# One shift per row, factored twice in eight runs of fifteen rows, in place of a double recurrence over eight shifts

## The diff under test

In place of eight shifts per row, one shift per row (partition) is factored, twice. The last bisection also notes whether a try at either edge of the interval hit the wanted count, and the first shift is set from that. `factors` cuts the 120 rows into eight runs of fifteen, multiplies up the three-term products of all runs from both ends together, for two starting vectors each (32 values per partition and operation), then carries the ratio from run to run, and forms the pivots as ratios of products. A first `twisted` with one refinement gives a corrected eigenvalue; it is kept if it lies within reach of the interval's part that the count of negative pivots points to, otherwise that part's middle is taken. A second `factors` and a `twisted` with three refinements give the result. The leaf of 15 rows keeps `round_whole`, and its bisection gets the longer end as well.

```diff
-REFINE, LEAF_REFINE = 3, 2
+REFINE, LEAF_REFINE = (1, 3), 2
+RUN = 15
+RUNS = N // RUN
...
         Qs = sb("Qs", P, N * TRIED_MOST)
-        Qu = sb("Qu", P, N * TRIED_LAST)
-        Qc = sb("Qc", P, N * TRIED_LAST)
+        Qu = sb("Qu", P, LEAF * TRIED_LAST)
+        Qc = sb("Qc", P, LEAF * TRIED_LAST)
+        DD = sb("DD", P, 2, N)
+        NE = sb("NE", P, 2, N)
+        ZZ = sb("ZZ", P, RUN + 2, 2 * RUNS, 2)
+        zt = sb("zt", P, 2 * RUNS, 2)
+        zs_ = sb("zs_", P, 2, 2 * RUNS, 2)
+        edge = sb("edge", P, 2, TRIED)
+        RR = sb("RR", P, 2, RUNS)
+        ry = sb("ry", P, 2, 2, 2)
+        rr = sb("rr", P, 2)
+        PP = sb("PP", P, RUN + 1, 2 * RUNS)
+        rP = sb("rP", P, RUN + 1, 2 * RUNS)
...
                 counts(TRIED)
-                ch.link(TS(cnt[:, 0:TRIED], cnt[:, 0:TRIED], row_no, None, ALU.is_le))
-                ch.link(dve.tensor_reduce(t1, cnt[:, 0:TRIED], AX, ALU.add))
+                ch.mark(TS(cnt[:, 0:TRIED], cnt[:, 0:TRIED], row_no, None, ALU.subtract))
+                ch.wait()
+                ch.mark(TS(sg[:, 0:TRIED], cnt[:, 0:TRIED], 0.0, None, ALU.is_le))
+                ch.mark(TS(edge[:, 0, :], cnt[:, 0:TRIED], 0.0, None, ALU.is_equal))
+                ch.mark(TS(edge[:, 1, :], cnt[:, 0:TRIED], 1.0, None, ALU.is_equal))
+                ch.wait(back=2)
+                ch.mark(dve.tensor_reduce(t1, sg[:, 0:TRIED], AX, ALU.add))
+                ch.wait(back=1)
+                ch.mark(dve.tensor_reduce(bi[:, 14:16], edge[:, :, :], AX, ALU.max))
+                ch.wait(back=1)
                 ch.link(TT(t1, t1, wk, ALU.mult))
...
-            def twisted(n, e, an, refine):
-
-                al, up, dn, ru, rd, z = (ev[:, i, 0:n] for i in range(6))
...
+            def twisted(n, e, an, refine, al, ends_too):
+                _, up, dn, ru, rd, z = (ev[:, i, 0:n] for i in range(6))
                 ch.wait()
                 gam, oh2 = ev[:, 6, 0:n], ev[:, 7, 0:n]
                 cum = ev[:, 6, 1:n + 1]
                 gs, yt, yb, Pd, Pu = (XB[:, i, 0:n] for i in range(5))
                 FD, FU = XB[:, 5, 1:n + 1], XB[:, 6, 0:n]
-                ch.mark(dve.reciprocal(rd[:, n - 1:n], dn[:, n - 1:n]))
-                ch.mark(dve.reciprocal(ru[:, 0:1], up[:, 0:1]))
+                if ends_too:
+                    ch.mark(dve.reciprocal(rd[:, n - 1:n], dn[:, n - 1:n]))
+                    ch.mark(dve.reciprocal(ru[:, 0:1], up[:, 0:1]))
...
             a, e, an = T[:, 0:N], T[:, N:2 * N], T[:, N + 1:2 * N + 1]
             bisect(2, N, a, e, an)
-            round_whole(N, a)
-            twisted(N, e, an, REFINE)
+            runs_begin()
+            is_low, is_high, centre, quarter, reach, step_, middle, move, below_ = (bi[:, i:i + 1] for i in range(14, 23))
+            ch.mark(TT(is_high, is_high, is_low, ALU.subtract))
+            ch.mark(TS(quarter, w, 0.25, None, ALU.mult))
+            ch.mark(STT(out=centre, in0=w, scalar=0.5, in1=lo, op0=ALU.mult, op1=ALU.add))
+            ch.wait(back=2)
+            ch.mark(TS(is_low, is_high, 0.5, None, ALU.mult))
+            ch.wait()
+            ch.mark(STT(out=lam, in0=is_low, scalar=w, in1=centre, op0=ALU.mult, op1=ALU.add))
+            ch.mark(TT(is_high, is_high, is_high, ALU.mult))
+            ch.wait()
+            ch.mark(STT(out=reach, in0=is_high, scalar=1.0, in1=quarter, op0=ALU.add, op1=ALU.mult))
+            ch.mark(STT(out=step_, in0=is_high, scalar=-1.0, in1=quarter, op0=ALU.add, op1=ALU.mult))
+            factors(a)
+            negative = rP.rearrange("p i b -> p (i b)")[:, 0:N]
+            ch.wait()
+            ch.mark(TS(negative, ev[:, 2, 0:N], 0.0, None, ALU.is_lt))
+            ch.mark(TT(reach, reach, reach, ALU.mult))
+            ch.wait(back=1)
+            ch.link(dve.tensor_reduce(below_, negative, AX, ALU.add))
+            ch.link(TS(below_, below_, row_no, None, ALU.is_le))
+            ch.link(TS(below_, below_, -2.0, 1.0, ALU.mult, ALU.add))
+            ch.mark(STT(out=middle, in0=below_, scalar=step_, in1=centre, op0=ALU.mult, op1=ALU.add))
+            twisted(N, e, an, REFINE[0], DD[:, 0, :], False)
+            ch.link(TT(move, lam, middle, ALU.subtract))
+            ch.link(TT(below_, move, move, ALU.mult))
+            ch.link(STT(out=move, in0=below_, scalar=reach, in1=move, op0=ALU.is_le, op1=ALU.mult))
+            ch.link(TT(lam, move, middle, ALU.add))
+            factors(a)
+            twisted(N, e, an, REFINE[1], DD[:, 0, :], False)
             al, z = ev[:, 0, 0:N], ev[:, 5, 0:N]
             TS(half, t0, 0.5, None, ALU.mult).then_inc(s_setv, 1)
             dve.wait_ge(s_setv, 5)
```

More of the change, by code:

```diff
@@ new lines, in factors @@
+            def factors(a):
[7 more added lines that the diff above has]
+                        ch.wait(back=1)
+                    else:
+                        ch.wait()
[25 more added lines that the diff above has]
+                    ch.mark(STT(out=run_view(r), in0=side(rP, g, 1), scalar=1e25, in1=side(PP, g, 0), op0=ALU.min, op1=ALU.mult))
@@ L673, in twisted @@
                     ch.link(TT(new, new, dn, ALU.add))
+                al = ev[:, 0, 0:n]
                 ch.mark(TT(al, z, z, ALU.mult))
@@ L828, in leaf_begin @@
                 round_whole(LEAF, La)
-                twisted(LEAF, Le, Ln_, LEAF_REFINE)
+                twisted(LEAF, Le, Ln_, LEAF_REFINE, ev[:, 0, 0:LEAF], True)
                 ch.mark(dve.tensor_copy(lv[:, 0:1], lam))
```

## The program it belongs to

```python
degv = A.sum(axis=0) + A.sum(axis=1) - jnp.diagonal(A)
Lap = jnp.diag(degv) - A
Ln = dinv[:, None] * Lap * dinv[None, :]
_, U = jnp.linalg.eigh(Ln)
agg = jnp.einsum('vn,bvd->bnd', U, features)   # features: relu(layernorm(x))
h = jax.nn.relu(agg @ W1 + b1)
x = h @ W2 + b2
...                                            # attention over pooled channels, batch norm, residual: z
return jnp.einsum('nv,bvd->bnd', U, z) + z     # and the block's input is added
```

## Baseline

| | |
|---|---|
| median of 3 runs | 754.54 us (754.12 to 755.65) |
| profiled execution, its own time | 754.09 us |
| span in the profile, slowest core | 752.3 us (cores 750.0 to 752.3) |
| VectorE (DVE) busy | 681.5 us, 91%, 4984 instructions |
| TensorE (PE) busy | 399.5 us, 53% |
| GpSimd (POOL) busy | 279.9 us, 37% |
| ScalarE (ACT) busy | 246.1 us, 33% |
| last work of ScalarE and GpSimd before the gap | ends at 497 us |

### Profiler output for the unedited kernel

The page is one execution under the profiler, slowest core; times in us unless marked ns, Lnnn a source line. Parts: engine busy times, 40 slices in busy tenths (PEclk is TensorE's granted clock), DMA queues, the critical chain, the costliest instruction groups (busy, mean ns, idle before and its releaser), DMA issues.

```text
span 752.3 us, 14224 instructions; the slowest of 8 cores (750.0 to 752.3 us)
## 1 busy us (share of the span) xinstructions
PE 399.5 (53%) x2444; PEld 318.9 (42%) x2444; DVE 681.5 (91%) x4984; ACT 246.1 (33%) x965; POOL 279.9 (37%) x1166
## 2 busy tenths in 40 slices
PE   4991067776655544333236136610001279999996
PEld 3880056665544433222114025500000158777874
DVE  6778999999999999999998999999999758888883
ACT  1220023344433434334322239810000035554452
POOL 2660046656665655555550013310000024344432
PEclk9999999999999999999999999955555579999997
DMA  4000000000000000000000003200000001121211
GB/s 89 1 2 0 0 2 1 2 2 2 1 2 1 2 2 1 2 2 1 2 3 0 14 27 93 80 0 0 1 0 0 0 1 54 53 77 56 53 54 53
DMA packets 9406, 13.88 MB, mean 18 GB/s; under 512 B 2666, under 2 KB 3298, under 8 KB 9315
## 3 DMA queue, kind: packets, MB, share of 16 engines
q1 hardware_dynamic: 9315, 12.97, 6.4%
HBM read 9.03 MB, written 3.93 MB: 17 GB/s over the span
## 4 chain that ended last, share of the span: by engine, by line
DVE 49%; PE 23%; issue 21%; ACT 3%; DMA 2%; POOL 1%; POOLq 0%; DVEq 0%; ACTq 0%; SPq 0%
PE bank L1911 9%; DVE F L904 3%; DVE yv L871 3%; DVE bank L862 2%; DVE bank L892 2%; DVE bank L855 2%; PE bank L1976 2%; DMA xin<-in_x_dram 2%; DVE q L909 2%; DVE lf L693 2%; DVE nw L896 2%; DVE k L918 2%; DVE qg L923 2%; DVE rv L880 1%; DVE Qs L527 1%
## 5 line engine op out<-in xcount | busy, mean ns | idle before, releaser
L1403 ACT ACTIVATE sq<-bank 119x1 f32<-119x1 f32 (+58 forms) x118 | 19.5, 165 | 256.0 <-PE bank L1778 256.0
L1786 PE MATMUL bank<-F,yv 119*119 119x2 f32 (+58 forms) x236 | 42.8, 250 | 103.8 <-DVE yv L871 102.3
L1786 PEld LDWEIGHTS bank<-F,yv 119*119 119x119 f32 (+58 forms) x236 | 32.6, 192 | 125.0 <-DVE yv L871 124.9
L1758 PE MATMUL bank<-C,F 118*118 118x118 f32 (+58 forms) x236 | 53.5, 322 | 34.4 <-DVE F L899 32.2
L1697 POOL TENSOR_TENSOR outL<-outA,outH 121x512 fp32r<-121x512 f32 x16 | 20.6, 1289 | 133.4 <-DVE outH L420 133.4
L1597 POOL TENSOR_TENSOR colp<-LQ,RPS 118x1 f32<-118x1 f32 (+58 forms) x117 | 21.8, 187 | 104.3 <-ACT RPS L1365 104.3
L1683 POOL TENSOR_TENSOR prn<-pr,rsum 128x512 f32<-128x512 f32 x32 | 33.2, 1057 | 55.9 <-DVE rsum L1313 55.9
L1766 PE MATMUL bank<-C,F 118*118 118x118 f32 (+58 forms) x236 | 51.4, 313 | 0.0
L1758 PEld LDWEIGHTS bank<-C,F 118*118 118x118 f32 (+58 forms) x236 | 32.2, 190 | 44.4 <-DVE F L899 41.9
L1876 PE MATMUL bank<-C,ev 120*120 120x120 f32 x1 | 0.5, 456 | 83.8 <-DVE bi L969 83.8
L1782 PE MATMUL bank<-F,LQ 119*119 119x1 f32 (+58 forms) x236 | 40.5, 240 | 0.0
(11 more groups left out here) (552 smaller groups left out, 1821.2 us busy)
## 6 DMA issues: line engine op xcount, KB each, us to landing
xin<-in_x_dram SPq DMA_DIRECT2D x16, 240.0 KB, 2.9
xres<-in_x_dram SPq DMA_DIRECT2D x16, 240.0 KB, 3.2
out_dram<-res SPq DMA_DIRECT2D x16, 240.0 KB, 2.5
w_sb<-in_L_gnn_W_dram SPq DMA_DIRECT2D x2, 256.0 KB
C<-consts_dram SPq DMA_DIRECT2D x1, 326.0 KB, 3.7
gwb<-in_L_gnn_g_w_dram SPq DMA_DIRECT2D x1, 60.0 KB
thb<-in_L_gnn_th_w_dram SPq DMA_DIRECT2D x1, 60.0 KB
phb<-in_L_gnn_ph_w_dram SPq DMA_DIRECT2D x1, 60.0 KB
```

The costliest lines, as they stand in the source:

```text
L1758: mm(bank[0][0:n, 0:n], spread(F[0:n, 3 * k + 4:3 * k + 5], n), ident[0:n, 0:n], start=True, stop=True).then_inc(s_row, 1)
L1786: mm(bank[4][0:m, k:k + 129:128], spread(yv[0:m, k:k + 1], m), F[0:m, 3 * k + 2:3 * k + 4], start=True, stop=True).then_inc(s_dy, 1)
```

## Measured

Faster: a run takes 3.5% less time than it did.

The changed kernel takes 727.79 us (727.29 to 728.31, 4 runs), the kernel before 754.37 us in the runs beside it: 26.6 us less, a ratio of 0.9645 (95% interval 0.9631 to 0.9660).

What follows compares the result with a forecast made beforehand. VectorE alone was taken to set the time where the change acts; 45 us added less 73 us removed gives -28 us, so 726 us was predicted, between 719 and 733 us in 8 cases of 10.

Steps and rivals of the forecast that it cites:

- The removed part: Double recurrence over eight shifts on VectorE, with the operations around it: forecast to save 73 us.
- the 119 rows: Rows of the removed double recurrence: 0.51 us each, 61 us in all.
- the operations around them: Around the removed recurrence: eight operations on 960 values at about 1.2 us each, with the small ones some 12 us.
- The added part: Two factorings, the additional twisted solution, and set-up, shift choice, step test and longer bisection ends: forecast at 45 us.
- A factoring: One new factoring by products, carry and ratios on VectorE: about 14.5 us, two 29 us.
- The fifteen steps: Product steps of one factoring, each two dependent operations on 32 values at an estimated 0.21 us: 6.5 us for fifteen.
- The carry: Carry over the eight runs in one factoring: 26 small links at 0.19 us, 5 us.
- the three operations on 256 values: Three linked operations in one factoring: 1.4 us.
- The additional solution: Added twisted solution with one refinement: about 5.5 us up to it, 3.3 us for it, 1.2 us behind, 10 us.
- the set-up, the choice of the shift, the test and the longer ends of the bisections: Remaining added work, including the longer ends of both bisections: some 6 us.
- The rival: In the new work, tiny operations with strided and repeated operands take about twice the estimate: some 77 us, 759 us; slower 0.03.
- One to one: What VectorE saves before the eigenvectors should move the end by as much; nothing else should become the limit.

## Afterwards

### Why the prediction was right: the chain of dependent operations

**Main cause.** The kernel became 26.6 us faster because the longest chain of dependent VectorE operations in the eigenproblem became shorter: a recurrence of 119 rows, each a reciprocal and a multiply-add that wait for each other, gave way to eight runs of fifteen rows worked on side by side. The operations on all rows of eight shifts around it went too (12.5 us in the kernel before). One factoring is now 15 steps of two dependent operations, 0.45 us each, and a carry of 26 dependent operations, 0.2 us each. In the trace of the kernel before, `round_whole` took 75.05 us; in the changed kernel all that stands in its place takes 48.4 us, on VectorE, the one engine that is busy there from about 497 us on, and what follows is as long as before (173.8 and 173.6 us).

**The parts, each alone.** One shift in place of eight, with the recurrence kept and one factoring, took 740.2 us: 14.2 us less than the kernel before. Factoring twice, with the recurrence still, took 809.8 us (one run): the second pass, with its own solution, set-up and test, costs 69.6 us. Products over runs in place of the recurrence, in both factorings, took 82.0 us off and end at 727.8 us. So -14.2 + 69.6 - 82.0 = -26.6 us. One shift for eight alone gives half of the gain (in the traces 7.3 us in the recurrence and 6.4 us in the operations around it), and the second pass takes more than that back: with an eighth of the values a row of the recurrence still took 0.46 us for 0.51. In the changed kernel the second pass (count, first solution, test, second factoring) takes 28.3 us. It is meant for the accuracy of the eigenpairs, which no run here measures, and not for time; a kernel that factors once, by products, was not run.

**Waits, not operations.** The prediction priced a step as two dependent operations of 0.21 us, 6.5 us for fifteen; the fifteen took 6.8 us. Putting a wait behind each product, with no operation more, made a step 0.67 us for 0.45 and the kernel 6.8 us slower, where 6.2 were expected. This differs from what the page "VectorE: DVE Perf Modes" of the Trainium skill advises (Rules for kernel authors: to minimise the count of chained operations, not the semaphores): for operations of 32 values a wait between two independent ones cost 0.11 us each, and the measurement decides.

For the recurrence that was replaced, the number of operations is a rival: a row has four, two chains side by side, and 0.46 us is also four times the 0.11 us after which an independent operation starts; the products have some 80 operations per factoring for some 480. Rows of the kernel before decide it. In its `bisect` a row of the recurrence also has two chains of two operations, on 16 values, and the last row has one chain alone. Start of a row (L520), of the next one, of the last one (L535), and of what follows the last one:

```profile
479.08 0.25 DVE L520 RECIPROCAL rq<-Qs 128x16 f32<-128x16 f32 x1
...
479.65 0.25 DVE L520 RECIPROCAL rq<-Qs 128x16 f32<-128x16 f32 x1
...
480.93 0.25 DVE L535 RECIPROCAL rq<-Qs 128x16 f32<-128x16 f32 x1
...
481.49 1.16 DVE L538 TENSOR_SCALAR Qs<-Qs 128x1920 f32<-128x1920 f32 x1
```

With four operations a row took 0.57 us, with two 0.56: half of the operations, the same two links, the same time.

**The terms.** The removed part was put at 73 us and was 75.0: the 119 rows were put at 61 us and took 62.5, since a stall beside GpSimd's work, for which the prediction had no term, added some 1.4 us, and the operations around them took 12.5 us for 12. The added part was put at 45 us and was 48.4. A factoring was put at 14.5 us and took 16.35 us undisturbed and 18.0 us with the same stall in it. The fifteen steps were put at 6.5 us, though two operations of 0.21 us each make 6.3, and took 6.8. The carry was right (5.2 us for 5), but the three operations on 256 values that prepare the ratios were mis-sized: put at 1.4 us, about 0.45 us for each, they took 2.7 us, since the reciprocal among them took 1.75 us. That is 1.3 us of the 1.85 us, and the kernel before had the price, in a reciprocal of 119 values:

```profile
560.43 0.89 DVE L607 RECIPROCAL ev<-ev 128x119 f32<-128x119 f32 x1
```

The additional solution was put at 10 us and took 9.8; the set-up, the choice of the shift, the test and the longer ends of the bisections were put at 6 us and took 4.2. Both sides came out longer than put, by 2.0 and by 3.4 us. The stall is in both and cancels but for 0.2 us; that what is left, 0.6 and 1.8 us, has one sign as well and partly cancels in the difference is luck. So -28 us was forecast and -26.6 came, 727.8 us for 726. The mechanism and nearly all of the terms were right.

**The rival.** The way to end slower was that small operations with strided and repeated operands take twice the estimate, with 77 us of new work, for 759 us. (Doubling the 29 us of the two factorings makes 74 us; what the rest is, the prediction doesn't say.) It didn't come: a product of 32 values with both took 0.19 us, no more than the rows of the kernel before suggest (0.20 us for 8 values of a reciprocal, 0.28 us for 120 values). The four operations on 120 strided values at a factoring's end took 0.35 to 0.38 us each, for 0.28 us of plain ones, but not twice.

**One to one.** The saved time reached the end whole, and no other engine became the limit: in both kernels ScalarE and GpSimd are idle from about 497 us until VectorE has the eigenvectors. In the other direction it held too: with the recurrence put back, the two factorings took 81.6 us more, and the kernel 82.0 us.

### What to carry to other kernels

Where one engine works alone through a recurrence on small operands, count the dependent operations in a row and price each at its duration and the gap behind it; the width hardly mattered here (0.46 us a row with one value, 0.51 with eight; 0.2 us a link with two to four values, 0.23 with 32). Working on parts of the recurrence side by side, with a carry behind them, can pay even at twice the passes, if the sum of the steps and the carry is far below the rows that it replaces (here 30 and 26 dependent operations for 238). Take the price of an operation from a row of the same kind: a reciprocal and a product of the same width aren't the same.

### What the runs showed of the hardware

**GpSimd's operation holds VectorE's up.** Both kernels have a stall near 495 us. The timeline of the kernel before, all engines, some lines left out:

```profile
494.80 1.26 POOL L1671 TENSOR_TENSOR w2L<-w_sb,w2H 128x512 fp32r<-128x512 f32 x1 [7.85 <-ACT id L1500]
494.84 1.24 DVE L587 SCALAR_TENSOR_TENSOR Qu<-rq,nE,Qu 128x8 f32<-128x8 f32 x1
496.00 0.19 DVE L580 RECIPROCAL rq<-Qs 128x8 f32<-128x8 f32 x1
496.01 0.72 POOL L1672 TENSOR_TENSOR fwL<-fw,fwH 121x256 fp32r<-121x256 f32 x1
496.12 0.20 DVE L582 RECIPROCAL rq<-Qu 128x8 f32<-128x8 f32 x1
496.23 0.53 DVE L584 SCALAR_TENSOR_TENSOR Qs<-rq,nE,Qs 128x8 f32<-128x8 f32 x1
```

and that of the changed kernel:

```profile
495.31 1.26 POOL L1781 TENSOR_TENSOR w2L<-w_sb,w2H 128x512 fp32r<-128x512 f32 x1 [7.84 <-ACT id L1610]
495.35 1.26 DVE L662 TENSOR_TENSOR ZZ<-zt,zs_ 128x32 f32<-128x32 f32 x1
496.53 0.72 POOL L1782 TENSOR_TENSOR fwL<-fw,fwH 121x256 fp32r<-121x256 f32 x1
496.65 0.65 DVE L658 TENSOR_TENSOR zt<-ZZ,DD 128x32 f32<-128x32 f32 x1
```

A VectorE operation with two tensors to read that starts while GpSimd's runs takes 1.24 us for 0.22, or 1.26 for 0.19, and ends within 0.05 us of it; the reciprocals, with one tensor, keep their 0.19 and 0.20 us beside the second GpSimd operation. The page "SBUF — State Buffer" of the Trainium skill (Who interferes with whom) says that a VectorE instruction with two SBUF inputs contends with a GpSimd instruction that reads SBUF, and that the order of issue decides who blocks; both traces agree, with 1.0 us lost by VectorE, which started second, at the first pair. The stall is in both kernels, with some 1.4 and 1.6 us in all, and so hardly a part of the difference; moving GpSimd's work away was not tried.

**A reciprocal costs six times a product per value.** In the changed kernel a reciprocal took 0.17 us for 2 values and 1.75 us for 256, 6.2 ns per value; a product took 0.19 us for 32 values and 0.42 us for 256, 1.0 ns per value. The page "VectorE: DVE Perf Modes" of the Trainium skill (First, the fixed hardware budget) says that a reciprocal is an iterative division with a repeat count of 8; no run here shows how the division is done, only its price.
